# Carry products as scalar_tensor_tensor, C rows from a repacked DRAM copy, first diagonals on two engines, and three changes of order

**Trace summary.** The page is one execution under the profiler, slowest core; times in us unless marked ns, Lnnn a source line. Parts: engine busy times, 40 slices in busy tenths (PEclk is TensorE's granted clock), DMA queues, the critical chain, the costliest instruction groups (busy, mean ns, idle before and its releaser), DMA issues.

```text
span 3845.5 us, 53653 instructions; the slowest of 8 cores (3810.1 to 3845.5 us)
## 1 busy us (share of the span) xinstructions
PE 3102.8 (81%) x16640; PEld 1564.0 (41%) x16640; DVE 2251.9 (59%) x1961; ACT 2044.3 (53%) x3279; POOL 1387.2 (36%) x909
## 2 busy tenths in 40 slices
PE   2946665777677657768889999999989999999998
PEld 1414433444344334445334444444424444444443
DVE  3949998999589968996664444444412222112333
ACT  4437776877577757885546656666680111132211
POOL 0128887888588857886820000000000000100000
PEclk7977776887788878889999999999999999999999
DMA  7322223654656463325461122121024333430111
GB/s 167 66 30 44 40 39 70 153 130 119 124 136 145 116 112 104 99 78 138 137 182 33 22 38 37 29 38 25 19 92 129 90 88 86 127 125 33 44 44 39
DMA packets 187918, 323.82 MB, mean 84 GB/s; under 512 B 61047, under 2 KB 106619, under 8 KB 185662
## 3 DMA queue, kind: packets, MB, share of 16 engines
q1 hardware_dynamic: 158510, 227.19, 22.0%
q0 software_dynamic: 29136, 93.21, 12.7%
HBM read 358.01 MB, written 82.69 MB: 115 GB/s over the span
## 4 chain that ended last, share of the span: by engine, by line
PE 48%; DVE 18%; issue 14%; ACT 8%; DMA 6%; SPq 4%; POOL 1%; DVEq 1%; ACTq 0%; POOLq 0%
PE psOV L1895 10%; DVE h_band L778 8%; PE psW L2079 7%; PE psW L2196 6%; PE psH L2177 6%; PE psOV L1926 5%; PE psS L1907 5%; SPq L201 4%; ACT da_all L817 3%; DVE caccB L453 2%; DMA wzD<-wzb 2%; PE psY L951 2%; DMA oB<-o_st 2%; PE psX L930 2%; PE psO L654 1%
## 5 line engine op out<-in xcount | busy, mean ns | idle before, releaser
L778 DVE TENSOR_TENSOR_SCAN h_band<-da_all,zcol,psX 128x1024 f16<-128x1024 f32 x512 | 1170.6, 2328 | 150.0 <-PE psX L935 147.1
L1030 POOL TENSOR_TENSOR hcD<-h_band,cb_sb 128x1024 f16<-128x1024 f16 x512 | 1079.5, 2125 | 299.6 <-DVE h_band L778 239.6
L817 ACT ACTIVATE da_all<-dtD,c_A 128x510 f32<-128x510 f32 x1024 | 651.4, 708 | 54.4 <-DVE h_band L778 53.7
L1964 ACT ACTIVATE attT<-psS 128x1024 bf16<-128x1024 f32 x512 | 496.0, 1021 | 311.2 <-PE psS L1907 311.0
L930 PE MATMUL psX<-diagP,uT 128*128 128x256 bf16 x2048 | 377.4, 317 | 275.1 <-DVE h_band L778 248.9
L1895 PE MATMUL psOV<-wvR,act_a 128*128 128x512 bf16 x1792 | 425.9, 381 | 0.0
L1844 DVE TENSOR_TENSOR vgt<-psOV,gv_tm 128x512 bf16<-128x512 f32 x224 | 155.0, 692 | 451.6 <-PE psOV L1895 451.6
L930 PEld LDWEIGHTS psX<-diagP,uT 128*128 128x128 bf16 x2048 | 199.3, 109 | 501.1 <-issue 444.0
L951 PE MATMUL psY<-hcD,c_id 128*128 128x256 f16 x2048 | 326.4, 299 | 0.4
L1926 PE MATMUL psOV<-attT,vaug 128*128 128x512 bf16 x1024 | 268.6, 379 | 39.3 <-DVE ost L1856 31.7
L201 POOL DMA_DIRECT2D wvR<-wv x32 | 24.4, 767 | 732.6 <-PE psOV L1895 632.7
(11 more groups left out here) (234 smaller groups left out, 3942.0 us busy)
## 6 DMA issues: line engine op xcount, KB each, us to landing
woD<-woutb SPq DMA_DIRECT2D x156, 256.0 KB, 3.8
gob<-go_sp SPq DMA_DIRECT2D x128, 256.0 KB, 4.0
wzD<-wzb SPq DMA_DIRECT2D x64, 256.0 KB, 3.8
wob<-wo POOLq DMA_DIRECT2D x16, 1024.0 KB, 9.3
wvR<-wv POOLq DMA_DIRECT2D x32, 512.0 KB, 7.4
qw<-woutb SPq DMA_DIRECT2D x36, 256.0 KB, 3.9
qw<-wqkb SPq DMA_DIRECT2D x33, 256.0 KB, 4.2
cb_sb<-xp_d SPq DMA_DIRECT2D x32, 256.0 KB, 19.4
```

Source lines behind the costliest of these rows:

```text
L778: inc(v.tensor_tensor_scan(hbuf(U), da_all[:, da_slot(U) * UW:(da_slot(U) + 1) * UW], xbuf(U), zcol[:, 0:1], op0=OP.mult, op1=OP.add), "scv")
L817: inc(s.activation(dst, src, AF.Exp, scale=c_A[:, dc * NN + n:dc * NN + n + 1]), "da")
L1030: inc(gp.tensor_tensor(hcD[U % NHC][:], hbuf(U), cb_sb[:, pos * UW:(pos + 1) * UW], op=OP.mult), "hp")
L1964: inc(s.activation(attT[:, o:o + 1024], S_slot(ab), AF.Exp, scale=0.125), "ex")
```

**Old kernel.**

| | before |
|---|---|
| time, median of 2 runs | 3873.56 us |
| profiled execution, its own time | 3847.24 us |
| its span on the slowest core | 3845.5 us |
| scan stage, about | 290 to 1785 us |
| TensorE busy | 3102.8 us (81%) |
| VectorE busy | 2251.9 us (59%) |
| ScalarE busy | 2044.3 us (53%) |
| GpSimd busy | 1387.2 us (36%) |

**Task.**

```python
def mamba(x):                                   # x: (S=2048, D=1024) per core
    xs, z = split(x @ in_proj_w.T)              # 2048 channels each
    xc = silu(causal_conv4(xs) + conv_b)
    dt_r, B, C = split(xc @ x_proj_w.T)         # 1, 16, 16 columns
    dt = softplus(dt_r * dt_w + dt_b)
    h_t[d, n] = exp(dt * A)[d, n] * h_{t-1}[d, n] + dt * B_t[n] * xc_t[d]
    y_t[d] = sum_n h_t[d, n] * C_t[n] + D[d] * xc_t[d]
    return (y * silu(z)) @ out_proj_w.T
def ffn(src):                                   # 16 heads of 64, 8 experts, top 2
    v = sum_e gv[s, h, e] * (src @ Wv[h, e])    # gate: sigmoid, top 2 of 8
    o = softmax(rope(q) rope(k)^T / 8) @ v
    src = ln(src + sum_{h, e} go[s, h, e] * o[h] @ Wo[h, e])
    return ln(src + relu(src @ W1 + b1) @ W2 + b2)
x = x + layernorm(mamba(layernorm(x)))
x = x + layernorm(ffn(layernorm(x)))
```

**Change tried.** The diff makes six edits. (1) The `carry1` products are written as `scalar_tensor_tensor` with a scalar of 1.0 instead of `tensor_tensor`; `carry0` stays. (2) The 16 C rows are also stored to a DRAM tensor `cb_d` laid out by chunk, half and state, and the loads of `cb_sb` read one run of 1024 elements (2 KB) for each partition instead of four of 256 elements. (3) Of the 32 products that build the first chunk's diagonals on GpSimd, the 16 of the first half are made by VectorE. (4) In the scan stage the pieces of the layer norm of each finished token tile stand one unit earlier in the program order of VectorE and ScalarE (the normed residual and its statistics from units 18 and 19 to 17 and 18). (5) In the heads stage `v_mm` stands before `attv` in TensorE's program. (6) In the Wo stage `w_norm(st - 2)` stands before the first `o2_mul` of tile `st`.

```diff
+    d_cb = nc.dram_tensor("cb_d", [4, 2, NN, 256], BF16, kind="Internal").ap()
...
             dma(sync, "xps", d_xpd[:, n * 512:(n + 1) * 512],
                 xp_sb[0:65, n * 512:(n + 1) * 512])
+            dma(sync, "xps", d_cb[n].rearrange("h s t -> s h t"),
+                xp_sb[32:48, n * 512:(n + 1) * 512].rearrange("s (h t) -> s h t", h=2))
...
+    def diag_ops(sb, n2):
+        o = diag(0, sb)[:, n2 * 256:(n2 + 1) * 256].rearrange("p (n c) -> p n c", n=2)
+        idb = bass.AP(c_id[:].tensor, c_id[:].offset, [c_id[:].ap[0], [0, 2], [1, 128]])
+        bcol = bass.AP(c_bT[:].tensor, c_bT[:].offset + sb * 16 + n2 * 2,
+                       [c_bT[:].ap[0], [1, 2], [0, 128]])
+        return o, idb, bcol
...
                 hl = h_band[:, b + 255:b + 2 * UW:256]
-                last = v.tensor_tensor(cyT[di % 2][:, o:o + 8], hl,
-                                       a0t[di % 2][:, o:o + 8], op=OP.mult)
+                last = v.scalar_tensor_tensor(cyT[di % 2][:, o:o + 8], hl, 1.0,
+                                              a0t[di % 2][:, o:o + 8], op0=OP.mult, op1=OP.mult)
...
         v.wait_ge(semn["xps"], C_XP_DONE)
+        v.wait_ge(semn["qc"], QS_CONST)
+        for n2 in range(8):
+            for sb in (0, 1):
+                o, idb, bcol = diag_ops(sb, n2)
+                inc(v.tensor_tensor(o, idb, bcol, op=OP.mult), "dgv")
...
-                if U == op_base(i) + 13:
+                if U == op_base(i) + 12:
                     ln_a(v, i)
+                if U == op_base(i) + 17:
+                    ln_c(v, i)
                 if U == op_base(i) + 18:
-                    ln_c(v, i)
-                if U == op_base(i) + 19:
                     ln_d(v, i)
...
-                    if Q == (op_base(i) + 20) // 2:
+                    if Q == (op_base(i) + 18) // 2:
                         ln_xrm(s, i)
-                    if Q == (op_base(i) + 26) // 2:
+                    if Q == (op_base(i) + 24) // 2:
                         ln_src(s, i)
...
-                    t.wait_ge(semn["dg"], 32)
+                    t.wait_ge(semn["dgv" if h == 0 else "dg"], 16)
...
         for n2 in range(8):
-            for sb in range(4):
-                diag_gp(sb, n2)
+            for sb in (2, 3):
+                o, idb, bcol = diag_ops(sb, n2)
+                inc(gp.tensor_tensor(o, idb, bcol, op=OP.mult), "dg")
...
-            r = d_xpd[32 + 4 * q:33 + 4 * q, :]
-            dma(sync, CBS[pos], cb_sb[:, pos * UW:(pos + 1) * UW].rearrange("p (n w) -> p n w", n=4),
-                bass.AP(r.tensor, r.offset + tc * TW + h * 256, [[0, 128], [S, 4], [1, 256]]))
+            r = d_cb[tc, h, 4 * q:4 * q + 4, :]
+            dma(sync, CBS[pos], cb_sb[:, pos * UW:(pos + 1) * UW],
+                bass.AP(r.tensor, r.offset, [[0, 128], [1, 1024]]))
...
+            p, l = i // 32, i % 32
+            if p + 1 < NP:
+                v_mm(2 * (p + 1) + l // 16, l % 16)
             if i >= 1:
                 attv(i - 1, 0)
                 attv(i - 1, 1)
-            p, l = i // 32, i % 32
-            if p + 1 < NP:
-                v_mm(2 * (p + 1) + l // 16, l % 16)
...
         for st in range(16):
+            if st >= 2:
+                w_norm(st - 2)
             for q in range(4):
                 o2_mul(st, q)
-                if q == 0 and st >= 2:
-                    w_norm(st - 2)
```

More of the change, by code:

```diff
@@ L576, in _emit @@
     WOS = [f"wo{i}" for i in range(NWO)]
-    mksem("dtr", "bx", "hp", "ysp", "uu", "ut", "ute", "sd", "dg", "hz", "a0i", "a0", "cy", "yi",
+    mksem("dtr", "bx", "hp", "ysp", "uu", "ut", "ute", "sd", "dg", "dgv", "hz", "a0i", "a0", "cy", "yi",
           "wz", "dgl0", "dgl1", "dsc", "trp", "tre", "xr0", "xr1", "ln", "lns",
@@ L732, in carry1 @@
                     hl = h_band[:, ((u0 + k) % NH) * UW + 255:((u0 + k) % NH + 1) * UW:256]
-                    last = v.tensor_tensor(cyT[di % 2][:, o + 4 * k:o + 4 * k + 4], hl,
-                                           a0t[di % 2][:, o + 4 * k:o + 4 * k + 4], op=OP.mult)
+                    last = v.scalar_tensor_tensor(cyT[di % 2][:, o + 4 * k:o + 4 * k + 4], hl, 1.0,
+                                                  a0t[di % 2][:, o + 4 * k:o + 4 * k + 4],
+                                                  op0=OP.mult, op1=OP.mult)
             else:
@@ L1006, in u_mul @@
                                  op=OP.mult), "a0i")
[L1008 to L1013, removed]
         gp.wait_ge(semn["qc"], QS_CONST)
```

**Predicted.** VectorE was taken to set the pace of the scan stage, part of its busy time being waits for GpSimd. The terms 78 + 7 + 11 + 16 + 15 = 127 us gave 3747 us; predicted 3748, range 3700 to 3812.

**Outcome.** Change in run time: -4.4%.

The changed kernel takes 3704.98 us (median of 2 runs, 3703.67 to 3706.29) where the kernel before took 3873.56 us. The ratio is 0.9561, 95% interval 0.9534 to 0.9588: 4.4% faster, 169 us. The profiled execution spans 3704.4 us on its slowest core, again core 1, against 3845.5 us. The traces so account for 141 us of it; the other 28 us lie within the spread of the kernel before, which in its later timings took between 3844.5 and 3891.01 us. Some executions ran with the cores of one die at a lower granted clock and took longer; the times and ratios given here leave them out.

The account below looks back on a forecast made before the run.

Parts of the forecast that it names:

- largest term: Scan stage, carry products on VectorE: the scalar_tensor_tensor form would not wait for GpSimd; excess 93 us, counted as 78 us.
- The main cause: Scan stage, shorter C loads on the SyncE queue: 5 us at the start and 6 at the three chunk changes.
- the case that the new form waits just the same: Carry products still held by GpSimd, with VectorE's diagonals and added stores on top: about 3885 us; chance of slower 0.02.
- The start of the scans: First diagonals, half moved off GpSimd: 9 us of the first scan's 18.28 us hold, less 2 for added stores.
- The heads stage: Heads stage: attv, waiting 31.7 us for the normalised output, no longer queued behind a value product: 16 us.
- The Wo stage: Wo stage: of 23.2 us that the transposes wait for the norm, 15 go.
- The norms one unit sooner: Scan stage, layer norm pieces placed one unit earlier: 0 us.

**Why the prediction was right in its time and wrong in its largest term.**

The prediction said 3748 us (its own sum gives 3747) in a range of 3700 to 3812; the time is 3704.98 us, inside it but near its lower end. The direction held, and the sum of 127 us was too small by 42. Its parts missed by much more than that. What made the kernel faster are the shorter loads of the C rows, which alone gave 73 us, and the two changes of order in the heads and Wo stages, which alone gave 69 us.

**The main cause, under-sized.** The prediction gave the shorter loads of the C rows 11 us. By the traces they are the largest part of the gain, 71.2 us between the first and the last scan: alone on the kernel before they gave a ratio of 0.9811 (73 us, with an interval of 42 to 105), and with them alone taken back out of the changed kernel the ratio went from 0.9561 to 0.9895, which is 129 of the 169 us. The prediction counted GpSimd's wait for C rows (24.6 us in all) and the z weights at the start. It missed who stood behind these loads in the queue of SyncE. At the change to the last chunk two diagonal loads occupied it for 10.62 us and two C loads for 6.25 us, the projection weights were issued late, TensorE, which takes its work in order, stood still for them (49.0 us in all before, 11.7 after), and the scans stood still for TensorE: 147.1 us of such waits in the kernel before, 48.0 us after. The evidence was in the kernel before: VectorE busy only 674.71 of 790 us in the second part of the scans. The prediction took that for TensorE and ScalarE being close limits; it was the chunk changes, where two windows of 50 us held 6 and 5 scans instead of some 19. From the first to the last scan core 5 took 1477.0 us before, 1412.7 with the shorter C loads alone and 1417.7 with the whole change. The Trainium skill, on its page "Perfetto Trace Analysis" in the section "DMA Instruction — HWDGE (DVE, Sync)", says that the bar of such an instruction covers the wait for the lock, the generation of the descriptors and the push of the semaphore on the issuing side, and not the movement of the data. By that rule a long bar of SyncE is a queue that is occupied, and the traces agree: the median bar of a C load fell from 2361 to 417 ns, and its landing from 19.4 to 6.7 us, when a load went from 512 packets to 128. Whether it is the number of packets or the distance of 4 KB between the old rows that made it slow to issue stays open.

**The largest term, wrong.** The prediction gave 78 us to the carry products, the small VectorE products that hand the last state of one scan to the next, since the tensor_tensor form waited for GpSimd and the scalar_tensor_tensor form, it said, would not. The wait was read rightly, the cure was not: with the new form alone the ratio is 0.999 (0.9959 to 1.002), and in the changed kernel the mean of the 8-column product is 891 ns, with a median of 142. The evidence offered, the norm's scalar_tensor_tensor that was not slowed, has an input in PSUM; the carry has both in SBUF. Written as products with a single streamed input, none of them lasted over 214 ns, but the untouched product behind them (`carry0`, which reads the states of the chunk before), with two SBUF inputs, was held in their place (median 1489 ns instead of 162), and the kernel took 3757.83 to 3762.72 us, longer than the changed one. The Trainium skill states the rule behind this hold on its page "SBUF — State Buffer", section "SBUF: two separate sides": a port pair is shared by VectorE and GpSimd as an exclusive lock for the whole instruction, and VectorE needs it in a two-port mode or with two SBUF inputs. By that rule both forms are held alike, and the runs agree; the scans, one of whose streamed inputs lies in PSUM, never lasted over 2348 ns in the changed kernel, against a median of 2323. The prediction had named the case that the new form waits just the same and given it 3885 us; it came true in that, and the kernel was faster all the same, since the other terms were larger than forecast.

**The start of the scans.** Forecast 7 us for the divided diagonals; the first scan starts 11.4 us earlier. But this term doesn't stand alone, as the sum assumed: in the changed kernel with the old C loads put back the sixth scan waited 27.16 us for the z weights and started at 316.43 us, later than the 305.32 us of the kernel before. It is a gain only beside the shorter loads.

**The heads stage, under-sized.** Forecast 16 us; the stage is 32.0 us shorter. The mechanism held: the waits of the products of attention and values for the normalised output of VectorE fell from 31.7 to 1.6 us once the value product that VectorE works on came first in TensorE's program. The prediction counted half of the wait where nearly all of it went.

**The Wo stage, under-sized.** Forecast 15 us of the 23.2 that the transposes waited for the norm; all of it went, and the stage is 27.4 us shorter. The two changes of order alone, this one and that of the heads stage, gave a ratio of 0.9823 (69 us, with an interval of 43 to 95).

**The norms one unit sooner.** Forecast 0. Not run alone. TensorE's wait for the normed tile, 28.1 us on core 5 with the C loads alone, is gone in the changed kernel, but its wait for the weights of the output projection rose from 5.3 to 18.6 us, and the stretch of the scans is no shorter (1412.7 and 1417.7 us), so nothing is left for them.

The single parts sum to 73 + 69 + 4 = 146 us of the 169, the 4 us of the new carry form being inside its interval; the start's 11 us, which need two of the edits, come on top, and the rest is inside the intervals and the spread of the kernel before. That the time fell into the range is luck, owed to errors that cancelled: 78 us of gain that did not come and some 130 us (71 in the scans, 32 in the heads, 27 in Wo) that came from terms forecast at 42.

**What to carry to other kernels.**

Where a queue feeds several consumers in order, ask of each load how long it occupies the queue and who stands behind it, not only when its own data lands; an in-order engine passes the delay of one late weight on to everybody. Look at the moments where the loads come in a heap (here the chunk changes), since a stage's average hides them. Before an operation is rewritten to escape another engine, compare where its inputs lie with those of the operations that are not held, and ask which operation behind it will take the wait over.

**What the runs showed that was not expected.**

A VectorE product of 8 columns, 131 ns at its shortest, stayed open up to 4317 ns beside three products of GpSimd: it was held until these back-to-back products had all ended, and not just the one that ran. That is not so for every sequence: with the single-column carries the held product ended at 363.20 us, with the one product of GpSimd that ran (363.17), though GpSimd went straight on with a product of other tensors at 363.14. What makes the difference stays open. The hold goes to the first VectorE operation with two SBUF inputs, so that taking it off one line put it on the next at a similar price (94.3 us busy in 64 operations). A load of 256 KB in 512 packets occupied the issuing queue for 2361 ns in the median (359 at its shortest), and one in 128 packets for 417 ns; the diagonal loads behind them, which did not change, fell from 10.62 to 0.85 us for two at the same chunk change. Four adjoining runs of 512 bytes, asked for as four, left the number of packets at the 175821 of one run of 2 KB.
